# A recurrent block over four sequences: one pipeline with plain float32 products in place of two passes with split products

### What is the reference?

```python
y = gelu(x @ w_y + b_y)                      # x is the normalized row
xb = x @ w_x + b_x
conv = conv_b + sum(conv_w[k] * pad(xb)[:, k:k + T] for k in range(4))
gate_x = sigmoid(conv @ w_ig + b_ig)
gate_a = sigmoid(conv @ w_ag + b_ag)
log_a = -8.0 * gate_a * softplus(a_param)
a, mult = exp(log_a), sqrt(1.0 - exp(2.0 * log_a))   # a = 0, mult = 1 at t = 0
h[t] = a[t] * h[t - 1] + gate_x[t] * conv[t] * mult[t]
x = x + (h * y) @ w_out + b_out
```

### Which lines change?

The loads, the constants and all four sequences stand in one block without a barrier inside. The rows of the first sequence are loaded ahead of the weights, and the split of the weights is gone: `wa` stays float32, and each product is one plain float32 matmul per 128 rows of the contraction. The engines go through rounds; in round r TensorE makes the two first products of sequence r, the gates of r-1, the transposes of r+1 and the output product of r-2, and the other engines follow the same shift. Banks 0 and 1 hold transposes and the y product, 2 and 3 the x product and the output, 4 to 7 the gates. The square of the decay comes from a second exponential with twice the scale, and the square root takes 1 minus it.

```diff
-            wa = [sba(f"wa{i}", [P, KD, MATS_A * L], F32R) for i in range(2)]
+            wa = sba("wa", [P, KD, MATS_A * L])
+                    sp.dma_start(vec[:, :], vecs).then_inc(p_v, 16)
+                    sp.dma_start(seq(0), x_rows[0, :, :, :]).then_inc(a_x[0], 16)
+                    for kk in range(KD):
+                        sp.dma_start(wa[:, kk, :], mats_a[kk * P:(kk + 1) * P, :]).then_inc(a_w[kk], 16)
+                    sp.dma_start(boutb[:, :], b_out.rearrange("(o d) -> o d", o=1).broadcast_to([P, D])).then_inc(p_b, 16)
+                    for b in range(1, B):
+                        sp.dma_start(seq(b), x_rows[b, :, :, :]).then_inc(a_x[b], 16)
...
+                    for r in range(ROUNDS):
+                        if r < B:
+                            for m in range(2):
...
+                                act.activation(cv[r % 2][:, m, :], bB[m][:, :], ACT.Identity, bias=cbx[:, m:m + 1],
+                                               scale=v(V_CW + TAPS - 1, m))
+                                act.activation(xb[r % 2][:, m, TAPS - 1:], bB[m][:, :], ACT.Identity, bias=v(V_BX, m)).then_inc(a_xb, 1)
...
+                                act.activation(yv[r % 3][:, m, :], bA[m][:, :], ACT.Gelu, bias=v(V_BY, m)).then_inc(a_y, 1)
...
+                                act.activation(dst[k % 2][:, m, :], bC[j][:, :], ACT.Sigmoid, bias=v(bias_, m)).then_inc(a_g, 1)
+                        if r + 1 < B:
+                            keep_turned(r + 1)
...
+                                act.activation(av[k % 2][:, m, :], sg[k % 2][:, m, :], ACT.Exp, scale=nsp[:, m:m + 1]).then_inc(a_e, 1)
+                                act.activation(a2[k % 2][:, m, :], sg[k % 2][:, m, :], ACT.Exp, scale=nsp2[:, m:m + 1]).then_inc(a_e2, 1)
...
+                                act.activation(a2[k % 2][:, m, :], a2[k % 2][:, m, :], ACT.Sqrt, bias=one[:, :], scale=-1.0).then_inc(a_m, 1)
...
+                    moments(0)
+                    moments(1)
+                    normal(0)
...
+                    normal(1)
+                    for r in range(ROUNDS):
+                        if r < B:
+                            conv(r)
+                        if 0 <= r - 1 < B:
+                            gated(r - 1)
+                        if r + 2 < B:
+                            moments(r + 2)
+                            normal(r + 2)
+                        if 0 <= r - 2 < B:
+                            add_out(r - 2)
+                        if 0 <= r - 1 < B:
+                            recur(r - 1)
...
+                    def product(bank, mat, m, src):
                         for kk in range(KD):
+                            last = pe.matmul(bank, wa[:, kk, mat * L + m * P:mat * L + (m + 1) * P], src[:, kk, :],
+                                             start=(kk == 0), stop=(kk == KD - 1))
+                        return last
...
+                    for r in range(ROUNDS):
+                        if r < B:
+                            pe.wait_ge(a_xt, KD * (r + 1))
...
+                            for m in range(2):
+                                product(bB[m][:, :], M_X, m, xT[r % 2]).then_inc(a_px, 1)
+                            for m in range(2):
+                                product(bA[m][:, :], M_Y, m, xT[r % 2]).then_inc(a_py, 1)
+                        k = r - 1
+                        if 0 <= k < B:
+                            pe.wait_ge(a_conv, 2 * (k + 1))
...
+                            for j in range(4):
+                                product(bC[j][:, :], (M_IG, M_AG)[j // 2], j % 2, cv[k % 2]).then_inc(a_gate, 1)
+                        if r + 1 < B:
+                            turn(r + 1)
+                        k = r - 2
+                        if 0 <= k < B:
+                            pe.wait_ge(a_hy, 2 * (k + 1))
...
-                if it == 0:
-                    clear([*a_x, *a_sems])
-                else:
-                    nc.all_engine_barrier()
+            nc.all_engine_barrier()
```

More of the change, by code:

```diff
@@ L164, in sba @@
                 return sb(name, shape, dt, a_ctx)
-            wa = [sba(f"wa{i}", [P, KD, MATS_A * L], F32R) for i in range(2)]
+            wa = sba("wa", [P, KD, MATS_A * L])
             vec = sba("vec", [P, NVEC * 2])
[L168 to L171, removed]
+            cbx, nsp, nsp2, sp1, sp2 = (sba(n, [P, 2]) for n in ("cbx", "nsp", "nsp2", "sp1", "sp2"))
             one = sba("one", [P, 1])
@@ L173, in hybrid_kernel @@
             boutb = sba("boutb", [P, D])
+            amv = sba("amv", [P, NT, 2])
+            astats = sba("astats", [P, NT, 6])
+            avare = sba("avare", [P, NT])
+            arstd = sba("arstd", [P, NT])
+            xn = [sba(f"xn{i}", [P, TT, D]) for i in range(2)]
+            xT = [sba(f"xT{i}", [P, KD, T]) for i in range(2)]
+            xb = [sba(f"xb{i}", [P, 2, TAPS - 1 + T]) for i in range(2)]
+            cv, gx, sg, av, a2 = ([sba(f"{n}{i}", [P, 2, T]) for i in range(2)] for n in ("cv", "gx", "sg", "av", "a2"))
@@ L175, in v, with seq @@
+            yv = [sba(f"yv{i}", [P, 2, T]) for i in range(3)]
+            hb = sba("hb", [P, 2, T])
             def v(which, m):
                 return vec[:, 2 * which + m:2 * which + m + 1]
[L179 to L188, removed]
-                        for kk in range(KD):
-                            sp.dma_start(stage_a[:, kk, :], mats_a[kk * P:(kk + 1) * P, :]).then_inc(p_wa[kk], 16)
+            def seq(b):
+                return x_all[:, b * TT:(b + 1) * TT, :]
@@ new lines, in hybrid_kernel @@
+            a_x = [sem(f"a_x{b}") for b in range(B)]
+            a_w = [sem(f"a_w{kk}") for kk in range(KD)]
+            (p_g, p_v, p_b, p_id, p_act, p_self, a_bn, a_ln, a_pool, a_rstd, a_xn, a_tp, a_xt, a_px, a_py, a_xb, a_y, a_cs,
+             a_conv, a_gate, a_g, a_gc, a_e, a_e2, a_m, a_fix, a_gm, a_scan, a_hy, a_o, a_xr, a_xsum) = (
+                sem(n) for n in (
+                    "p_g", "p_v", "p_b", "p_id", "p_act", "p_self", "a_bn", "a_ln", "a_pool", "a_rstd", "a_xn", "a_tp", "a_xt",
+                    "a_px", "a_py", "a_xb", "a_y", "a_cs", "a_conv", "a_gate", "a_g", "a_gc", "a_e", "a_e2", "a_m", "a_fix",
+                    "a_gm", "a_scan", "a_hy", "a_o", "a_xr", "a_xsum"))
@@ L191, in _ @@
                         for kk in range(KD):
[L192 to L195, removed]
+                            for t in range(TT):
+                                last = pe.transpose(bA[kk][:, t * P:(t + 1) * P], xn[b % 2][:, t, kk * P:(kk + 1) * P], ident[:, :])
@@ L196, in _ @@
+                            last.then_inc(a_tp, 1)
+                    def product(bank, mat, m, src):
                         for kk in range(KD):
[L197 to L271, removed]
-                        dve.wait_ge(p_act, 3)
-                        dve.scalar_tensor_tensor(out=nsp[:, :], in0=vec[:, 2 * V_AP:2 * V_AP + 2], scalar=0.0,
-                                                 in1=sp1[:, :], op0=ALU.max, op1=ALU.add).then_inc(p_self, 1)
-                        dve.wait_ge(p_self, 2 * KD + 3)
-                        dve.tensor_scalar(nsp[:, :], nsp[:, :], -8.0, None, ALU.mult).then_inc(p_self, 1)
@@ L277, in hybrid_kernel @@
-                nc.all_engine_barrier()
-            def pair(name, shape, dt=F32):
-                return [sba(f"{name}{b}", shape, dt) for b in range(PAIR)]
-            xTh = pair("xTh", [P, KD, T], F32R)
-            xTl = pair("xTl", [P, KD, T], F32R)
-            xb = pair("xb", [P, 2, TAPS - 1 + T])
-            cv = pair("cv", [P, 2, T])
-            gx = pair("gx", [P, 2, T])
-            av = pair("av", [P, 2, T])
-            yv = pair("yv", [P, 2, T])
-            xn = [a_[:, :, :].rearrange("p m t -> p (m t)").rearrange("p (t d) -> p t d", t=TT) for a_ in av]
@@ L292, in hybrid_kernel @@
-            sh, sl = xTh, xTl
-            a_x = [sem(f"a_x{b}") for b in range(PAIR)]
-            (a_bn, a_ln, a_rstd, a_xn, a_tp, a_hi, a_lo, a_ps, a_xb, a_y, a_conv, a_chi,
-             a_clo, a_gate, a_g, a_e, a_na, a_m, a_hy, a_hyh, a_hyl, a_o, a_xr, a_self, a_pool,
-             a_xsum, a_conv_step, a_gm, a_scan) = a_sems = [
-                sem(n) for n in (
-                    "a_bn", "a_ln", "a_rstd", "a_xn", "a_tp", "a_hi", "a_lo", "a_ps",
-                    "a_xb", "a_y", "a_conv", "a_chi", "a_clo", "a_gate", "a_g", "a_e", "a_na", "a_m", "a_hy",
-                    "a_hyh", "a_hyl", "a_o", "a_xr", "a_self", "a_pool", "a_xsum",
-                    "a_conv_step", "a_gm", "a_scan")]
@@ new lines, in product @@
+                            last = pe.matmul(bank, wa[:, kk, mat * L + m * P:mat * L + (m + 1) * P], src[:, kk, :],
+                                             start=(kk == 0), stop=(kk == KD - 1))
+                        return last
+                    pe.wait_ge(p_id, 28)
+                    turn(0)
+                    for kk in range(KD):
+                        pe.wait_ge(a_w[kk], 16)
```

(31 more changed lines are left out.)

357 lines of the change are left out of this document (184 added, 173 removed).

### What did one profiled run look like?

How to read it: one execution, slowest core, us unless ns; L and a number is a source line. 1 busy time by engine, 2 the same in 40 slices (tenths; PEclk the granted TensorE clock), 3 DMA queues, 4 the chain that set the end, 5 groups by cost and what they waited for, 6 DMA issues and landing times. The chain is left out here.

```text
span 907.9 us, 13302 instructions
## 1 busy us (share of the span) xinstructions
PE 670.1 (74%) x4036; PEld 500.7 (55%) x4036; DVE 513.7 (57%) x1316; ACT 345.1 (38%) x687; POOL 304.7 (34%) x571
## 2 busy tenths in 40 slices
PE   0834936376999903588898999889899755799970
PEld 0734736376999903455455455546434355699960
DVE  3766664873544428475765747574655427644426
ACT  1660755111344302224546545555525320144420
POOL 2302103374255524341441514142410365045550
PEclk9976867577999966567999779979967777899995
DMA  6001005353444235244433324333100154344328
GB/s 246 1 0 47 1 0 123 89 188 106 134 142 129 71 137 176 93 141 141 159 123 131 105 95 141 108 127 107 36 1 1 36 134 148 99 142 141 105 76 283
DMA packets 76335, 96.78 MB, mean 107 GB/s; under 512 B 6668, under 2 KB 66284, under 8 KB 76012
## 3 DMA queue, kind: packets, MB, share of 16 engines
q1 hardware_dynamic: 33228, 38.97, 15.0%
q10 hardware_dynamic: 35360, 35.93, 11.8%
q0 software_dynamic: 7680, 21.05, 6.6%
HBM read 34.61 MB, written 61.18 MB: 106 GB/s over the span
## 5 line engine op out<-in xcount | busy, mean ns | idle before, releaser
L1521 DVE TENSOR_REDUCE nmx<-bank 128x1 f32<-128x512 f32 (+3 forms) x176 | 104.5, 635 | 64.3 <-PE bank L1209 51.9
L789 POOL DMA_INDIRECT ydst<-yo_m,idb_m x96 | 92.1, 959 | 129.1 <-ACT yo_m L840 84.8
L1338 ACT ACTIVATE pball<-bank 128x384 f32<-128x384 f32 (+1 forms) x192 | 90.5, 523 | 101.2 <-PE bank L1233 101.2
L1029 PE MATMUL bank<-w2m_m,uT_m 88*128 (+1 forms) x512 | 123.5, 385 | 0.0
L1029 PEld LDWEIGHTS bank<-w2m_m,uT_m 88*128 88x128 f32 x512 | 94.5, 195 | 10.9
L919 DVE SCALAR_TENSOR_TENSOR uu_m<-th_m,bank 128x352 f32<-128x352 f32 x64 | 33.3, 521 | 108.7 <-ACT th_m L834 108.6
L679 POOL DMA_INDIRECT xreg<-xnm,slot x64 | 63.6, 993 | 59.5 <-DVE slot L672 41.2
L834 ACT ACTIVATE th_m<-bank 128x352 f32<-128x352 f32 x64 | 29.6, 463 | 105.7 <-PE bank L999 105.7
L1203 PE MATMUL bank<-kT,qT 64*128 64x128 f32 (+3 forms) x256 | 55.8, 465 | 15.2 <-DVE nmx L1521 15.0
L999 PE MATMUL bank<-w1m,xgt_m 128*128 x384 | 65.2, 313 | 0.0
L1230 PE MATMUL bank<-qT,kT 64*128 64x128 f32 (+3 forms) x256 | 59.8, 463 | 4.1 <-ACT pball L1338 3.3
(11 more groups left out here) (244 smaller groups left out, 1397.7 us busy)
## 6 DMA issues: line engine op xcount, KB each, us to landing
xreg<-zrow ACTq DMA_DIRECT2D x34, 1032.0 KB, 5.1
xg_m<-xreg SPq DMA_DIRECT2D x96, 129.0 KB, 2.1
w2m_m<-w SPq DMA_DIRECT2D x2, 2816.0 KB
pball<-ydst SPq DMA_DIRECT2D x16, 256.0 KB, 4.3
gy_m<-ydst SPq DMA_DIRECT2D x16, 256.0 KB, 4.3
w1m<-w SPq DMA_DIRECT2D x2, 1496.0 KB, 10.5
xreg<-zrow SPq DMA_DIRECT2D x16, 129.0 KB, 2.4
x_all<-x SPq DMA_DIRECT2D x4, 512.0 KB, 6.1
```

The source lines that it names most:

```text
L789: pool.indirect_dma_start(out=ydst, out_offset=bass.IndirectOffsetOnAxis(ap=idb[p % NID][:, i:i + 1].bitcast(U32), axis=0), in_=yo[p % NY] ...
L1029: ins = pe.matmul(eY[i % 2][:, k * D:(k + 1) * D], uT[i % 2][:, k, m, :], w2f[:, cols], start=(m == 0), stop=(m == 1))
L1338: act.activation(pb[v % 2 * HG + 2 * pair_ + k][:, 0:w], SB[n % 3][:, 0:w], ACT.Exp).then_inc(c_p, 1)
L1521: dve.tensor_reduce(nmx[u % 2][:, h % 2, h // 2:h // 2 + nh, qt], XB[k % 2][:, 0:nh * (qt + 1) * P].rearrange("p (h w) -> p h w", h=nh), A ...
```

### What were the times without the change?

| | |
|---|---|
| time, median of 3 | 903.54 us |
| the profiled execution: its time, its span | 909.62 us, 907.9 us |
| busy over the span: TensorE, VectorE, ScalarE, GpSimd | 670.1, 513.7, 345.1, 304.7 us |
| stretch 23 to 45 us: TensorE, VectorE, ScalarE busy | 19.18, 16.47, 13.69 us of 22 |
| stretch 45 to 70 us: the same, and granted clock | 11.13, 16.09, 15.50 us of 25, 0.73 |
| stretch 70 to 100 us: the same, and granted clock | 16.51, 16.36, 6.63 us of 30, 0.65 |
| one load of a table of ScalarE (gelu, sigmoid, exp, sqrt need one each in a pass) | 1.28 us |
| longest wait of TensorE's transposes for the normalized rows, to 145 us | 24.0 us of 38.7 in 4 |

### Did it help?

The kernel now needs 3.6% less time.

The changed kernel takes 875.44 us, the median of four runs (865.91 to 881.44), against 904.43 us for the kernel before on the same chip (903.42 to 906.63). The ratio is 0.9641, with a 95% interval of 0.9559 to 0.9724. The ratios here leave out executions in a slower state of the chip, of these four the one of 881.44 us.

The account below looks back on a forecast made before the run. TensorE was to set the recurrent block's rounds: start near 17 us, rounds of 14, 16, 20 and 20 us, then 26 us, ending near 113 instead of 141 us. With the rest unchanged, 28 us less: 876 us, range 864 to 892.

Parts of the forecast that it names:

- All three engines fit a round of 19 to 21 us, and TensorE sets it: Recurrent block, work per sequence: TensorE about 19 to 20 us, ScalarE near 17.5, VectorE near 17, so TensorE bounds it.
- The price of a plain product: Recurrent block, TensorE: one plain float32 product of 512 columns was to take 0.87 to 0.96 us.
- Four table loads of 1.28 us in ScalarE's list: Recurrent block, ScalarE's work per sequence: four table loads of 1.28 us beside 18 evictions and functions, near 17.5 us in all.
- The start near 17 us: Head of the recurrent block: first product near 17 us, as the first normalization stands behind the second sequence's moments.
- The sum: Whole recurrent block: start, four pipeline rounds and final stages added up to an end near 113 instead of 141 us.
- Round 0: First pipeline round of the recurrent block, from the first product near 17 us: claimed to take 14 us.
- The round of the last sequence: Fourth pipeline round of the recurrent block: claimed to take some 20 us, like the third.
- second round: Second pipeline round of the recurrent block: claimed to take 16 us.
- drain: End of the recurrent block after the four rounds: last gates, decay, scan and output, claimed to take 26 us.
- The way to a slower kernel: TensorE at its lower clock through the pipeline: rounds of 38 us, block's end near 185, 947 us; chance of slower 0.05.

### Why was the prediction right?

The forecast was 876 us by way of a recurrent block that ends at 113 instead of 141 us, with nothing else moved. The time came out at 875.44 us, from a block that ends at 107.87 us.

**The main cause.** The four sequences run as one pipeline in which TensorE hardly stops, for at most 0.94 us at a time from 27 to 88 us. From its first long product to the last residual sum the block needs 90.4 us (17.48 to 107.87) instead of 112.2 us (28.75 to 140.92), and it starts 11.3 us earlier; together these are the block's 33.0 us. The runs lead there in three steps. With the plain products alone in the old two passes the block ended at 146.3 us, 5.4 us later than before. With the pipeline and the plain products, but all rows still loaded behind the experts' weights, it ended at 115.9 us, 30.5 us earlier than those two passes: this is the pipeline's part. With the rows ahead of the experts' weights as well it ends at 107.9 us, 8.0 us earlier.

The plain products, a loss by themselves, suit the pipeline: with split products in the changed kernel, arranged so that TensorE's waits for the low parts are short, the block ended at 118.4 us, 22.5 us earlier than before but 10.5 us later than with plain ones. The plain products take the copies and low parts out of the lists of VectorE and ScalarE, and TensorE's granted clock stayed at 1.00 with them from 30 to 90 us. Of the 10.5 us, 2.3 us lie ahead of the first long product; how the rest divides between lists and clock, and whether another order of the split work would shrink it, wasn't measured.

**"All three engines fit a round of 19 to 21 us, and TensorE sets it": right, a little high.** The rounds of the third and fourth sequence started at 44.75 and 64.02 us, 19.3 us apart, and TensorE stopped for at most 0.94 us between 27 and 88 us. ScalarE was as full (9.9 of 10 us in two stretches) and was the strongest rival. But its own list took 16.3 us from one sequence to the next without a wait (51.12 to 67.41 us), and with one of its exponentials moved back to VectorE, 1.4 us per sequence, the rounds still started 19.3 us apart and the block ended at 108.0 us, so it didn't set the round.

**The price of a plain product, 0.87 to 0.96 us for 512 columns: right, at its low end.** Eight of them take 6.87 to 6.97 us, 0.86 to 0.87 us each.

**Four table loads of 1.28 us in ScalarE's list: right.** In the changed kernel a copy of 1.08 us begins at 43.62 us, the load begins at 44.72 us and the exponential at 46.01 us, so a change of tables costs about 1.3 us in all. The Trainium skill, in "ScalarE: Activation LUTs", section "What ACT_TABLE_LOAD costs", has the same 1283 ns and adds a drain of about 1380 ns to every change; no drain of that kind stands between these operations, and the measurement decides. By that rule four changes would add an estimated 5.5 us to ScalarE's list of a round.

**The start near 17 us: right in the number and in the wait, but not in what brought the gain.** The first long product starts at 17.48 us. It stands behind the moments of the second sequence, as said: with the block's weights loaded ahead of the first rows the first moments came 3.3 us later, but the block's end only 0.5 us. What brought the start forward is the place of all rows ahead of the experts' weights, two loads of 1496 KB: with the rows behind them the first moments came at 18.48 instead of 5.09 us and the block ended 8.0 us later. The forecast had named only the weight split and the barrier as what goes from ahead of the rows; without the split, in two passes, the first moments came only 0.3 us earlier. With the rows last the first long product still started 2.8 us earlier than before the change (25.91 against 28.75 us). Most of that lies behind the first moments: from there to the first long product it took 7.4 us, and 9.8 us in the two passes with plain products, where two sequences instead of one are normalized ahead of the products. The Trainium skill, in "DMA: Bandwidth & Descriptors", section "Queues, rings and completion order", says that descriptors of one ring are consumed in order; by that rule the rows wait for what was issued ahead of them, and the trace agrees: issued from 5.99 us on behind the two loads the first rows were there at 18.48 us, issued at 1.26 us ahead of them at 5.09 us.

**The sum was 5 us too long.** The terms were mis-sized in two places. Round 0 was priced at 14 us, with no working shown, and took 11.5 us (17.48 to 29.00): its eight long products took 8.85 us, since only the first records start 0.86 us apart (18.46, 19.32, 20.17 us) and the later ones 0.43 us. The round of the last sequence was priced like the one before it, 20 us, and took 17.3 us (64.02 to 81.29), because it has no transposes left and doesn't end in the wait for a residual sum. The rest agreed: second round 16 us against 15.8, drain 26 us against 26.6.

**That the time hit 876 us is partly chance.** The block gained 33.0 us, 5 more than forecast, while the medians differ by 29.0 us and the two profiled executions by 35.7 us. The stages behind the block aren't touched by the change, but their time varies: the attention took 355.0 us in the profiled execution before, 351.9 us after, and 346.9 us in the run with the rows last. The shortest of the three has the highest mean granted clock there, 0.86 against 0.83 in the other two; what makes it differ between executions stays open.

**The way to a slower kernel, TensorE at the lower clock through the pipeline, didn't come.** The granted clock was 1.00 in every stretch from 30 to 90 us, the upper of the two levels (2.4 GHz). It fell behind the last gates, where TensorE waited 6.59 us for the scan, and there the last output products took 6.58 us instead of 3.62. In the pipeline with split products, where TensorE stopped for up to 5.73 us between rounds, the clock was 0.66 and 0.69 in two of the stretches. The Trainium skill, in "TensorE: Matmul & The Clock Gate", section "What's actually happening", says that "the default state is throttled, and activity releases the throttle"; these rows agree.

### What carries over to other kernels?

When an engine idles because a pass goes through its stages one after the other, shift the items against each other first, and then ask which cheaper or costlier form of an operation suits the pipeline: by the block's end the plain product lost 5.4 us in two passes and won 10.5 us in the pipeline, where it takes work from VectorE and ScalarE and keeps TensorE busy. Look at what stands ahead of the first load in its queue, not only at what it feeds: here 3 MB of weights for a later stage, issued ahead of the rows, cost 8.0 us at the block's end, and the weights that the block itself needed 0.5 us. Where single executions spread by 10 us, read the end of the changed stage from the trace.

### What was not expected of the hardware?

- The granted clock reads 1.00 for the stretches from 20 to 40 us of the kernel before, yet a set of three split products of 512 columns takes 1.27 us there at first (starts at 30.18 and 31.45 us) and 0.68 us later (38.22 and 38.90 us). In the second pass a set takes 1.28 us too at first (94.70 and 95.98 us), and there the granted clock reads 0.50 (93 to 97 us). So it seems that the lower level ahead of the first rise doesn't show in that column; the distance between the starts shows it.
- VectorE turned a 128x512 float32 tile into float32r in about 0.37 us (two in 0.75 us), where ScalarE's copy took 0.58 us (two in 1.15 us).
- The same attention took 346.9 to 355.0 us in three executions. In the run with the rows last it went as after the change until its last 68 us, where one stretch of 40 us had a granted clock of 0.81 against 0.65 after the change.
